# Fusion block on one core: expert rows added in the output, attention's end, routing and input scaling reordered

## The diff under test

The residual rows are stored straight into the output tensor, which gets 256 spare rows behind the 2560, the experts' rows are added to it there, and the copy at the end goes; the spare rows are cut off on the host. In the projection ScalarE scales the input of batches 2 and 3, and VectorE rounds them only. SyncE's loads of the last batch's sums and context move from the end of attention's block to the start of routing's, and the router's inputs are issued ahead of the store of the inverted sums and of the bias rows. The inverses of the early sums are made in two halves. The output bias of batch 1 and those behind it wait until the context of the last batch is in. The router's logits are computed from `hs` itself: TensorE transposes residual rows, and VectorE takes off the mean times the sum of the gate's weights and multiplies with the inverse deviation. TensorE's and ScalarE's orders change with it. The routing probabilities and their one-hot weightings move behind the products that find the tokens, and the comparison that makes `lane_is` is made in two halves.

```diff
@@ -113,7 +113,7 @@
         d_w = dram("d_w", (EXP_N, P, 3 * WPART), BF16)
-        d_acc = dram("d_acc", (TOK + UNIT, L))
+        d_acc = out
         d_bias = dram("d_bias", (B, COMPS, 2, L))
...
@@ -175,6 +175,8 @@
         s_oin = ctx.enter_context(nc.semaphore("o_inputs_in"))
+        osb = [sb(f"osb{u}", [P, T], c=middle) for u in range(2)]
+        s_ost = [ctx.enter_context(nc.semaphore(f"context_out{u}")) for u in range(2)]
...
@@ -939,7 +941,9 @@
         s_scales, s_gtok = sem("chunk_scales_ready"), sem("token_scales_ready")
+        s_steps = sem("chunk_steps_inverted")
         LAST = B - 1
+        SCALED = (2, 3)
         QK = [(w, o, b) for w in range(2) for b in range(B) for o in range(IT)]
...
@@ -1001,6 +1005,14 @@
                 act.copy(gtok[rows], g[rows, :, half]).then_inc(s_gtok, 1)
+            act.wait_ge(s_steps, 1)
+            for b in SCALED:
+                act.wait_ge(s_centred[b // LAST], b + 1 if b < LAST else 1)
+                for i in range(IT):
+                    for c in range(NB):
+                        x = xT[:, b, i, c * CHUNK:(c + 1) * CHUNK]
+                        ins = act.activation(x, x, ACT.Copy, scale=quant.s[:, i, b * NB + c:b * NB + c + 1])
+                ins.then_inc(s_scaled, 1)
             act.wait_ge(s_pturn, 1)
...
@@ -1108,10 +1120,15 @@
             quant.scales(dve, chain, 0, s_scales)
+            dve.sem_inc(s_steps, 1)
             def quantize(b):
-                dve.wait_ge(s_centred[b // LAST], b + 1 if b < LAST else 1)
-                quant.apply(dve, chain, b, xT[:, b], qF[:, b], s_q)
+                if b in SCALED:
+                    dve.wait_ge(s_scaled, SCALED.index(b) + 1)
+                    quant.round(dve, chain, b, xT[:, b], qF[:, b], s_q)
+                else:
+                    dve.wait_ge(s_centred[0], b + 1)
+                    quant.apply(dve, chain, b, xT[:, b], qF[:, b], s_q)
...
@@ -1294,13 +1311,13 @@
             for c in range(1, R + 1):
-                step(NI - 2, c)
                 if c == 1:
...
                     sp.dma_start(sums[0:EARLY * HEADS], heads[0:EARLY * HEADS, HD]).then_inc(s_sumin, 16)
-                elif c == 2:
-                    sp.wait_ge(s_rs, 1)
+                step(NI - 2, c)
+                if c == 2:
+                    sp.wait_ge(s_rs, 2)
                     sp.dma_start(d_sum[0:EARLY * HEADS], sums[0:EARLY * HEADS]).then_inc(s_rout, 16)
...
@@ -1310,7 +1327,7 @@
                     load_inverses(sp, 1)
-                else:
+                elif c == 4:
                     load_context(sp, 2)
...
@@ -1319,10 +1336,6 @@
                     load_o(sp)
-            for u in range(2):
-                sp.wait_ge(s_ost[u], 8 * NG + 1)
-            load_late_sums(sp)
-            load_context(sp, EARLY)
...
@@ -1479,9 +1492,10 @@
                 maxima(NI - 2, c)
-                if c == 2:
+                if c >= 2:
+                    part = sums[0:EARLY * HEADS, (c - 2) * T // 2:(c - 1) * T // 2]
                     dve.wait_ge(s_sumin, 16)
-                    dve.reciprocal(sums[0:EARLY * HEADS], sums[0:EARLY * HEADS]).then_inc(s_rs, 1)
+                    dve.reciprocal(part, part).then_inc(s_rs, 1)
             for c in range(R):
...
@@ -1674,11 +1690,10 @@
-            sp.wait_ge(s_rs, 2)
-            store_late_inverses(sp)
-            put_bias(0)
-            sp.wait_ge(s_rout, 16 + 16 * LATE_PARTS)
-            load_inverses(sp, EARLY)
+            for u in range(2):
+                sp.wait_ge(s_ost[u], 8 * (B * HEADS // 4) + 1)
+            load_late_sums(sp)
+            load_context(sp, EARLY)
             for dst, src in ((gw[:], a["gate_wT"].rearrange("(i p) e -> p i e", p=P)),
...
@@ -1688,6 +1703,11 @@
                 sp.dma_start(dst, src).then_inc(s_rin, 16)
+            sp.wait_ge(s_rs, 3)
+            store_late_inverses(sp)
+            put_bias(0)
+            sp.wait_ge(s_rout, 16 + 16 * LATE_PARTS)
+            load_inverses(sp, EARLY)
             put_residual(0)
...
@@ -1706,6 +1726,8 @@
                 pool.wait_ge(s_bout[b // EARLY], 16)
+                if b == 1:
+                    pool.wait_ge(s_ctx[EARLY], 16 * 2 * IT)
                 for half in range(2):
...
@@ -1728,6 +1750,10 @@
                 ins.then_inc(s_centred[b], 1)
+
+            def turned_rows(b, rows):
+                for c in rows:
+                    copy_turned(b * COMPS + c)
...
@@ -1756,13 +1782,13 @@
             deviations(0)
-            scale(2)
+            scale(2, turned=0)
             centre(3)
-            scale(3, turned=0)
+            scale(3)
             for b in range(1, B):
+                turned_rows(b, range(GATES_FIRST))
                 deviations(b)
-                for r in range(b * COMPS, (b + 1) * COMPS):
-                    copy_turned(r)
+                turned_rows(b, range(GATES_FIRST, COMPS))
             act.wait_ge(s_d, 1)
...
@@ -1780,12 +1806,11 @@
             def turn(r):
-                pe.wait_ge(s_xn, r + 1)
+                pe.wait_ge(s_h2, r + 1)
                 if r >= 2:
...
                 for i in range(IT):
-                    mm = pe.transpose(ps[:, 4 + r % 2, i * P:(i + 1) * P],
-                                      xn[:, r // COMPS % 2, r % COMPS, i * P:(i + 1) * P], ident[:])
+                    mm = pe.transpose(ps[:, 4 + r % 2, i * P:(i + 1) * P], hs[:, r, i * P:(i + 1) * P], ident[:])
                 mm.then_inc(s_turn, 1)
...
@@ -1796,9 +1821,15 @@
-            def rows(b):
-                for c in range(COMPS):
+            def rows(b, which):
+                for c in which:
                     row(b * COMPS + c)
+
+            def gate_sums():
+                pe.wait_ge(s_bt, 2)
+                for i in range(IT):
+                    mm = pe.matmul(ps[:, 3, 0:EXP_N], ones[:], gw[:, i], start=i == 0, stop=i == IT - 1)
+                mm.then_inc(s_gsum, 1)
...
@@ -1808,38 +1839,50 @@
-            def gates(b):
-                pe.wait_ge(s_rin, 160)
-                for r in range(b * COMPS, (b + 1) * COMPS):
-                    turn(r)
-                    if r > b * COMPS:
-                        logits(r - 1)
-                logits((b + 1) * COMPS - 1)
+            def gate(r):
+                turn(r)
+                if r:
+                    logits(r - 1)
+
+            def gates(b, which):
+                for c in which:
+                    gate(b * COMPS + c)
...
             bias_rows(0, quant)
-            rows(0)
+            rows(0, range(COMPS))
+            pe.wait_ge(s_rin, 160)
+            gates(0, range(COMPS))
             last.tensor(pe, 0)
             bias_rows(1, last)
-            rows(1)
-            gates(0)
-            rows(2)
-            gates(1)
-            rows(3)
-            gates(2)
-            gates(3)
+            rows(1, range(COMPS))
+            gate_sums()
+            for b in range(1, B - 1):
+                gates(b, range(GATES_FIRST))
+                rows(b + 1, range(OB))
+                for c in range(GATES_FIRST, COMPS):
+                    gates(b, [c])
+                    rows(b + 1, [c])
+            gates(B - 1, range(COMPS))
+            logits(TILES - 1)
...
-            for k, cols in enumerate((slice(0, 2), slice(2, NS))):
-                pe.wait_ge(s_place, k + 1)
+            for n in range(PAIRS):
+                if n % TILES == 0:
+                    pe.wait_ge(s_place, n // TILES + 1)
+                mm = pe.matmul(ps[:, 2, 0:2 * COLS], lane_is[:, n], col_is[:, n, 0:2].rearrange("p s c -> p (s c)"),
+                               start=n == 0, stop=n == PAIRS - 1)
+            mm.then_inc(s_token, 1)
+            for k in range(NS - 2):
+                pe.wait_ge(s_share, k + 1)
                 for n in range(PAIRS):
-                    mm = pe.matmul(ps[:, 2 + k, 0:(cols.stop - cols.start) * COLS], lane_is[:, n],
-                                   col_is[:, n, cols].rearrange("p s c -> p (s c)"), start=n == 0, stop=n == PAIRS - 1)
-                mm.then_inc(s_token, 1)
+                    mm = pe.matmul(ps[:, 3, k * COLS:(k + 1) * COLS], lane_is[:, n], col_is[:, n, 2 + k],
+                                   start=n == 0, stop=n == PAIRS - 1)
+            mm.then_inc(s_token, 1)
...
@@ -1888,7 +1931,6 @@
                     dve.wait_ge(s_x2[b % 2], 16 * (b // 2))
-                    dve.wait_ge(s_turn, COMPS * (b - 1))
                 for r in range(b * COMPS, (b + 1) * COMPS):
...
@@ -1924,9 +1966,13 @@
+            dve.wait_ge(s_gsum, 1)
+            chain(dve.tensor_tensor(wk[:], spread(mv[:, :, 0]), ps[:, 3, 0:EXP_N].unsqueeze(1).broadcast_to([P, TILES, EXP_N]), ALU.mult))
             dve.wait_ge(s_lg, TILES)
-            chain(dve.tensor_tensor(lg[:], ps[:, 7, 0:TILES * EXP_N].rearrange("p (t e) -> p t e", e=EXP_N),
-                                    gbias[:].unsqueeze(1).broadcast_to([P, TILES, EXP_N]), ALU.add))
```

(58 more changed lines are left out.)

## What the kernel has to compute

```python
def attn(h):                                   # 32 heads of 16
    result, ch_bias = chunk_decompose(h)       # chunks of 64 rows, int4 with a scale per group of channels
    proj = lambda w, w_dq_t, b: result @ w_dq_t + ch_bias @ w.T + b
    Q, K, V = proj(q_w, WQ, q_b) * scaling, proj(k_w, WK, k_b), proj(v_w, WV, v_b)
    ctx = softmax(Q @ K.T) @ V                 # in each batch and head
    r2, cb2 = chunk_decompose(ctx)
    return r2 @ WO + cb2 @ o_w.T + o_bias

def ffn(x):
    logits = x @ gate_w.T + gate_b
    top_vals, top_idx = top_k(logits, 2)
    routing = softmax(top_vals)
    for e in range(8):
        h = x @ w1[e].T + b1[e]
        y = h[:, 0::2] * sigmoid(1.702 * h[:, 0::2]) * (h[:, 1::2] + 1)
        out += (y @ w2[e].T + b2[e]) * sum(routing * (top_idx == e))[:, None]

h = concat(tok(x), txt(x_txt))
h = h + attn(layernorm(h))
h = h + ffn(layernorm(h))
```

## Where the time went without the edit

| | |
|---|---|
| time, median of 3 | 1636.45 us (1632.8 to 1639.46) |
| the profiled execution | 1634.87 us, span 1633.0 us |
| PE busy | 1250.6 us (77%) |
| DVE busy | 1195.4 us (73%) |
| ACT busy | 840.8 us (51%) |
| POOL busy | 368.3 us (23%) |
| mean granted TensorE clock | 0.89 |
| HBM read, written | 208.85 MB, 90.32 MB |

### Its profile

One profiled execution on the slowest core, in us unless ns is written; L12 is line 12 of the kernel. 1 busy time (PEld: TensorE's weight loads), 2 busy tenths in 40 slices (PEclk: granted clock), 3 DMA queues, 4 the chain that ended last, 5 costly groups with the idle time before them and its releaser, 6 DMA issues. The chain is left out here.

```text
span 1633.0 us, 29916 instructions
## 1 busy us (share of the span) xinstructions
PE 1250.6 (77%) x10109; PEld 725.9 (44%) x10230; DVE 1195.4 (73%) x2040; ACT 840.8 (51%) x1752; POOL 368.3 (23%) x229
## 2 busy tenths in 40 slices
PE   0248257838899999999997988328549999999993
PEld 0236223313344444444443433005447777777772
DVE  7985999978888888888886878379655555555551
ACT  3675323523667777677775757753114444444441
POOL 4000200021334443333330021100022323323321
PEclk9958668966999999999998999657569999999997
DMA  5000305996666777777654662654359999999965
GB/s 163 0 1 1 114 0 186 304 233 154 185 185 183 197 192 193 207 200 203 183 142 77 128 163 83 114 110 150 133 181 360 313 309 310 308 305 310 307 190 148
DMA packets 115228, 294.92 MB, mean 181 GB/s; under 512 B 20006, under 2 KB 54822, under 8 KB 104676
## 3 DMA queue, kind: packets, MB, share of 16 engines
q1 hardware_dynamic: 90396, 210.09, 42.7%
q0 software_dynamic: 23712, 81.28, 18.6%
q10 hardware_dynamic: 1056, 2.79, 0.5%
HBM read 208.85 MB, written 90.32 MB: 183 GB/s over the span
## 5 line engine op out<-in xcount | busy, mean ns | idle before, releaser
L1505 ACT ACTIVATE pT<-p 128x512 f32<-128x512 f32 x800 | 422.3, 607 | 194.3 <-PE p L1396 107.8
L1468 DVE TENSOR_REDUCE mxa<-p 128x1 f32<-128x512 f32 x640 | 409.6, 681 | 106.0 <-PE p L1378 105.5
L1378 PE MATMUL p<-ks,qs 96*128 96x512 bf16 x640 | 255.1, 401 | 45.2 <-DMA vs<-d_v 24.1
L1396 PE MATMUL p<-qs,ks 128*128 128x512 bf16 x560 | 217.1, 388 | 33.0 <-DMA qs<-nmT 22.3
L1414 PE MATMUL p<-pT,vs 128*32 128x128 f32 (+1 forms) x2560 | 207.3, 442 | 1.4 <-ACT pT L1505 1.4
L2160 PE MATMUL p<-x,w 128*128 128x256 bf16 (+1 forms) x1728 | 145.5, 246 | 0.0
L2160 PEld LDWEIGHTS p<-x,w 128*128 128x128 bf16 x1728 | 133.5, 98 | 13.8
L1414 PEld LDWEIGHTS p<-pT,vs 128*32 128x32 f32 x2560 | 67.1, 109 | 154.2 <-issue 109.7
L2130 POOL DMA_INDIRECT d_acc<-yo,slot_row x47 | 74.6, 1588 | 266.7 <-DVE yo L2278 233.0
L1378 PEld LDWEIGHTS p<-ks,qs 96*128 96x128 bf16 x640 | 62.5, 98 | 148.7 <-DVE mxa L1468 59.3
L1346 POOL CAST xT<-xT 128x2048 bf16<-128x2048 f32 x24 | 45.4, 1891 | 300.4 <-PE p L1414 288.6
(11 more groups left out here) (413 smaller groups left out, 1981.3 us busy)
## 6 DMA issues: line engine op xcount, KB each, us to landing
w<-d_w SPq DMA_DIRECT2D x18, 2048.0 KB, 10.0
d_w<-xT POOLq DMA_DIRECT2D x24, 1024.0 KB, 6.4
shared<-d_w SPq DMA_DIRECT2D x10, 2048.0 KB, 7.7
w<-d_w SPq DMA_DIRECT2D x18, 1024.0 KB, 10.8
xT<-in_w1T POOLq DMA_DIRECT2D x16, 1024.0 KB, 10.8
qs<-d_q SPq DMA_DIRECT2D x192, 80.0 KB, 3.6
ks<-d_k SPq DMA_DIRECT2D x192, 80.0 KB, 3.7
d_v<-xT SPq DMA_DIRECT2D x20, 512.0 KB, 4.6
```

What stands on the lines that cost most here:

```text
L1378: mm = pe.matmul(out, qs[u][0:STACK, h, q], ks[u][0:STACK, h, 0:512], start=True, stop=True)
L1396: mm = pe.matmul(out, ks[u][:, h, k], qs[u][:, h, 0:512], start=True, stop=True)
L1468: dve.tensor_reduce(mxa[u][:, h, qt:qt + 1], bank, AX.X, ALU.max, negate=True).then_inc(s_mfree, 1)
L1505: act.activation(dst, ps[:, second_bank(c, s)], ACT.Exp).then_inc(s_p, 1)
```

## Measured

The edit saved 3.3% of the run time.

The changed kernel takes 1582.12 us (median of 4, 1577.52 to 1587.84) against 1637.95 us for the kernel before: a ratio of 0.9665, 95% interval 0.9625 to 0.9705, or 55.8 us less. On another chip it took 1580.29 us against 1637.18, ratio 0.9670 (0.9647 to 0.9694). The profiled execution took 1577.52 us with a span of 1575.7 us; it was the fastest of the four, so the two profiled spans lie a little further apart (57.3 us) than the medians.

A forecast was written before the change was run, and what follows sets the result against it. Outside attention the experts' products end a serial path, and each edit acts on such a path, so savings add: 17 + 5.6 + 11 + 9.5 + 2 = 45 us, taking 1636 to 1591 us, between 1579 and 1607.

The forecast's parts named there:

- The copy at the end: End of the program: without the final copy it ends once the last rows are added, about 17 us less.
- VectorE's two scalings in the projection: Projection: VectorE scales two batches fewer, 2.81 us each, while ScalarE waits in that stretch; 5.6 us less.
- The feared lateness of ScalarE's scalings: Projection: smaller risk that ScalarE's scaling arrives late, 19 us for two batches if it goes as in attention's end.
- Attention: Early sums: no gain, only a risk of three held-up groups costing 58 us, giving 1649 us; thought unlikely.
- The feared wait: Attention: SyncE waiting for the second half of the inverted sums while last groups want loads, 19 us a group at least.
- The barrier and the bias: Attention's end: transfers behind the barrier, up to 6 us, and batch 0's bias first; together 6 to 16, likeliest 11 us.
- only the first batch's go ahead now: Output bias: transfers for three batches started together while VectorE stood 14.20 us; now only the first batch's go ahead.
- The router's inputs ahead of the bias rows: After attention: SyncE issues these inputs first, 16 us of issuing, so bias rows may come out at 1041 to 1049 us.
- The logits: Router: logits no longer wait for normalized rows; most of VectorE's 10.82 us wait goes, 9 to 10 us less.
- The places: Finding tokens: splitting the 5.49 us comparison brings tokens some 2.5 us earlier; moved weightings give back up to 1.

## Looking back

### Why the prediction was right, and where its terms were off

The prediction gave 1591 us, 1579 to 1607, and faster with a chance of 0.95; the kernel took 1582.12 us, 55.8 us less. Serial stretches went as forecast, nothing hid behind them, and so their savings add: of the 57.3 us between the two profiled spans the copy at the end brought 15.2, the logits 9.9, the barrier 6.7, the input scaling 5.6 and the finding of the places 1.8, together 39 us where the prediction had 45. The largest single cause was not in its sum: attention lost 16.6 us between its first and last context in these two profiles, because SyncE now loads the early sums ahead of the next group's work. With that load alone moved the kernel took 1624.15 us, 10.6 us less. That the total came within 9 us is in part luck: terms priced 6 us too high in all stood against one priced at nothing.

- **The copy at the end, forecast 17 us.** Right in kind: 15.2 us by the spans, and with the copy alone left out the kernel took 1619.14 us, 13.4 us less than before. The close costs some 3.5 to 4 us after the last transfer, not 2.
- **VectorE's two scalings in the projection, 5.6 us.** Right to a tenth: from ScalarE's centring to the first scaled Q products 46.6 us became 41.0, and alone the edit brought 5.6 us. The feared lateness of ScalarE's scalings did not come: they took 19.2 us and were done 5.3 us before VectorE rounded the last batch.
- **Attention, forecast nothing but a risk.** This is the step that failed. The prediction saw in the new order of the early sums only a danger (SyncE waiting for the second half while the last groups want their loads) and gave it no gain. In the kernel before, SyncE issued the load of the sums behind the store and the 13 loads of a group step; VectorE stood 7.99 us for it and then 4.15 us in the reciprocal, and with no maxima ScalarE ran dry for 12.5 us in one piece. With only this load moved ahead that stall was 4.0 us and the kernel took 1624.15 us, 10.6 us less (5.7 to 15.5 by its interval of 0.9905 to 0.9965). With only the halving, 1631.67 us, a ratio of 0.9998, nothing. Over all profiles attention took 11.7 us less with the load ahead (599.8 us against 611.5 in the mean), so some 5 of the 16.6 us are the luck of one profile. The feared wait did not occur: the second half was inverted at 890.73 us, and SyncE issued its store at 891.14, straight behind the loads of the last group.
- **The barrier and the bias, forecast 6 to 16 us for both, likeliest 11.** 6.7 us, all from the barrier (forecast up to 6); with the loads alone moved behind it, the kernel took 1631.17 us, 3.9 us less. The bias gave nothing: VectorE waited 14.6 us where it had waited 14.2. Two effects cancelled. From GpSimd's issue to the addition it took 18.6 us instead of 20.5, as the other batches were held back; but from SyncE's store of the bias rows to GpSimd's issue it took 3.9 us instead of 2.0. It is 3.8 to 4.4 us in every kernel that issues the router's inputs ahead of this store and keeps the bias transfer, and 2.0 to 2.1 us in every one that issues them behind it, the one with only the loads moved included, so the new place of these inputs has most likely paid for what the holding back gained; no run moved them alone. The step "only the first batch's go ahead now" took the other batches for the contender. Sent together again, they cost 4 us (39.2 us from the centring to the first addition, 35.2 without), while what contends most is the last batch's inverses on SyncE's queue: with these held back too the bias was in 9.8 us after its issue instead of 18.6.
- **The router's inputs ahead of the bias rows, feared to hold them back to 1041 to 1049 us.** This did not come true. SyncE stored the bias rows 12.8 us after ScalarE's first centring, where it had been 12.7, because issuing the ten inputs took 4.9 us and not the 16 us that the prediction carried over from the old trace (17.7 us there, first issue to end of the last). The rows, kernel before and then changed:

```profile
1046.27 0.48 SPq L1690 DMA_DIRECT2D gw<-in_gate_wT  x1
...
1062.74 1.25 SPq L1690 DMA_DIRECT2D my_lane<-in_lane_no  x1
```

```profile
1005.18 0.47 SPq L1705 DMA_DIRECT2D gw<-in_gate_wT  x1
...
1009.62 0.43 SPq L1705 DMA_DIRECT2D my_lane<-in_lane_no  x1
```

- **The logits, forecast 9 to 10 us.** Right: 9.9 us, VectorE's wait ahead of them going from 10.8 to 1.4 us. Put back as they were, source and order, they cost 13.6 us in the stage and the kernel took 1598.76 us. Whether the source (residual rows instead of normalized ones) or the new order did it is open.
- **The places, forecast 2.5 us less up to 1.** Right in size: tokens 3.0 us sooner, and 1.2 us given back. The mechanism was only half right. The prediction gave the gain to the split of the comparison and took the moved weightings for a cost. But with two of the three weightings back in VectorE's way, and the comparison still split, tokens came 4.0 us later, later than in the kernel before: the split gains nothing without the move. The giving back is not the later gate shares but GpSimd, whose issue of a gather takes 1.63 to 1.68 us instead of 0.95 to 1.01 while VectorE makes the weightings; with two of them out of its way the issues were short again.

### What to carry to other kernels

In a stage whose engines feed one another in a ring, look for the longest single wait of each engine and ask which instruction of a queue engine stood ahead of the transfer that ended it; moving one load ahead of an unrelated wait was worth more here than most of the rearranged arithmetic. When a transfer is late, find out by holding back one neighbour at a time which one it shares the engines with, since the neighbour of the same kind may matter least. And where ten rows have to be spread over 640 tokens, a one-hot product on an idle TensorE beat an accumulating transfer of 1.3 MB here, where that transfer had to share: 1570.5 us against 1580.3.

### What the runs showed of the hardware that was not expected

- An accumulating transfer of batch 0's bias (two issues of 640 KB) took 9.8 us alone from GpSimd's issue to its use, and 18.6 us beside four loads of 320 KB from SyncE's queue.
- SyncE's issuing of the same ten small loads took 17.1 to 20.5 us in the six kernels where it came while GpSimd's bias transfers ran, and 4.6 to 6.0 us in the eight where it came ahead of them. What lengthens an issue was not tested.
- While VectorE ran operations with two inputs in SBUF (bf16, 128 x 1880, 2.1 us each), GpSimd's issue of an indirect transfer took 0.65 us longer (1.65 against 1.0 us); only the first of a row of gathers took the same 2.17 to 2.18 us whether one or three such operations followed. The Trainium skill, "GPSIMD Engine Reference", section "Specifications", names contention of GpSimd with VectorE instructions that have two SBUF inputs; the trace agrees, with this size.
- TensorE's granted clock decided what the one-hot products cost. Where TensorE had idled 7.02 us before them they ran at a granted clock of 0.50 (1.2 GHz) and the ten passes took 8.90 us; where it had idled 1.35 us they began at 1.00 (2.4 GHz) and took 5.71 us, though the clock fell during the last of them (0.67 from 1020 to 1021 us, then 0.50). The windows of the two kernels (start:end, length, busy us and instructions of PE, PEld, DVE, ACT and POOL, then the granted clock, the transfer engines' share, GB/s):

```profile
1022.00:1025.00 3.00, 3.00 (x4) 1.08 (x4) 2.30 (x4) 3.00 (x14) 0.00 (x0) 0.50 0.20 64
```

```profile
1016.00:1019.00 3.00, 1.92 (x5) 0.94 (x6) 2.94 (x5) 2.91 (x13) 0.00 (x0) 1.00 0.66 154
```

- The same attention order took 594.8 to 604.2 us in nine profiled executions, four of them at 594.8 to 597.6 us and five at 601.3 to 604.2, with none between. What parts them was not looked into. It is as much as most of the single edits are worth, so these were read from the stages rather than from the totals.
